# Where the third and fourth groups' queries are made in the second attention block

## The edit

The second block's loop is entered with the sums of groups 0 to 2, the norms of 0 to 2, and the queries of groups 0 and 1; group 1's stack is made in unit 0. Group 2's tokens, queries and stack, and all of group 3's steps, are placed in units 0 to 8 of the tables. The weight splits go from units 3, 4, 5, 6 to 6, 7, 9, 10. The warm-up has 13 matmuls for 12 and waits for the last row written back (s_back) and not for the first group's rows read in (s_got). ScalarE loads the exp table ahead of the block's first steps. The PSUM banks of two tiles and two waits follow.

```diff
-WARM_SUM = 12
+WARM_SUM = 13
...
 PE_QUERIES (second block)
-              [(-1, "tokens", 0), (-1, "queries", 0), (-1, "tokens", 1), (-1, "tokens", 2), (-1, "queries", 1),
-               (-1, "stack", 0), (-1, "tokens", 3), (-1, "queries", 2), (-1, "stack", 1), (0, "queries", 3),
-               (1, "stack", 2), (3, "stack", 3)]]
+              [(-1, "tokens", 0), (-1, "queries", 0), (-1, "tokens", 1), (-1, "stack", 0), (-1, "queries", 1),
+               (0, "stack", 1), (0, "tokens", 2), (2, "queries", 2), (4, "stack", 2), (6, "tokens", 3),
+               (7, "queries", 3), (8, "stack", 3)]]
 ACT_QUERIES (second block)
-               [(-1, "tokens", 0), (-1, "keys", 0), (-1, "high", 0), (-1, "tokens", 1), (-1, "high", 1),
-                (-1, "tokens", 2), (-1, "stack", 0), (-1, "tokens", 3), (-1, "high", 2), (-1, "stack", 1),
-                (0, "high", 3), (1, "stack", 2), (2, "stack", 3)]]
+               [(-1, "tokens", 0), (-1, "high", 0), (-1, "tokens", 1), (-1, "stack", 0), (-1, "high", 1),
+                (0, "stack", 1), (0, "tokens", 2), (1, "high", 2), (3, "stack", 2), (5, "tokens", 3),
+                (6, "high", 3), (7, "stack", 3)]]
 DVE_QUERIES (second block)
                [(-1, "sum", 0), (-1, "sum", 1), (-1, "norm", 0), (-1, "sum", 2), (-1, "norm", 1),
-                (-1, "sum", 3), (-1, "norm", 2), (-1, "norm", 3), (-1, "low", 0), (-1, "low", 1),
-                (-1, "stack", 0), (-1, "low", 2), (-1, "stack", 1), (0, "low", 3), (1, "stack", 2),
-                (2, "stack", 3)]]
+                (-1, "low", 0), (-1, "norm", 2), (-1, "stack", 0), (-1, "low", 1), (0, "stack", 1),
+                (1, "sum", 3), (2, "low", 2), (3, "norm", 3), (3, "stack", 2), (6, "low", 3), (7, "stack", 3)]]
...
-WEIGHT_TURNS = [[6, 7, 8, 9], [3, 4, 5, 6]]
+WEIGHT_TURNS = [[6, 7, 8, 9], [6, 7, 9, 10]]
...
+        def tokens_bank(a, g):
+            return (BR, BND)[g % 2] if a == 0 else (BR, BND, BR, BR)[g]
+
+        def queries_bank(a, g):
+            return (BY, BMX, BY, BND if a == 0 else BY)[g]
...
             for a in range(2):
+                if a == 1:
+                    load_table(ACT.Exp, 2 + a)
                 query_steps(a, -1)
-                load_table(ACT.Exp, 2 + a)
+                if a == 0:
+                    load_table(ACT.Exp, 2 + a)
... attend(a, u), u == 0
-                    pe.wait_ge(s_qstA, GROUPS * (a + 1))
-                    pe.wait_ge(s_qstD, GROUPS * (a + 1))
+                    if a == 0:
+                        pe.wait_ge(s_qstA, GROUPS)
+                        pe.wait_ge(s_qstD, GROUPS)
... project(a, g)
+                if a == 1 and g == 0:
+                    pe.wait_ge(s_qstA, 2 * GROUPS)
+                    pe.wait_ge(s_qstD, 2 * GROUPS)
... tokens_in(a, g)
+                if a == 1 and g == 3:
+                    pe.wait_ge(s_qstA, GROUPS + 3)
+                    pe.wait_ge(s_qstD, GROUPS + 3)
...
-            pe.wait_ge(s_got[0], 16)
+            pe.wait_ge(s_back[0], 16 * E * SC)
             warm_up(WARM_SUM)
             attention(1)
```

More of the change, by code:

```diff
@@ L719, in attention_input @@
                 if a == 0:
-                    act.activation(dst, ps[:, tokens_bank(g), 0:GQ], ACT.Identity, scale=col[:, V_GAMMA:V_GAMMA + 1],
+                    act.activation(dst, ps[:, tokens_bank(a, g), 0:GQ], ACT.Identity, scale=col[:, V_GAMMA:V_GAMMA + 1],
                                    bias=col[:, V_BETA:V_BETA + 1]).then_inc(s_inT, 1)
                 else:
-                    act.copy(dst, ps[:, tokens_bank(g), 0:GQ]).then_inc(s_inT, 1)
+                    act.copy(dst, ps[:, tokens_bank(a, g), 0:GQ]).then_inc(s_inT, 1)
             def high_queries(a, g):
@@ L732, in high_queries @@
                     act.wait_ge(s_q, GROUPS + g + 1)
-                    act.activation(qhi[:, g % 2, :], ps[:, queries_bank(g), 0:GQ], ACT.Identity,
+                    act.activation(qhi[:, g % 2, :], ps[:, queries_bank(a, g), 0:GQ], ACT.Identity,
                                    bias=col[:, V_BQ:V_BQ + 1]).then_inc(s_qhi, 1)
@@ L958, in _, with queries @@
                          next_keys=next_keys)
-            def queries(g):
+            def queries(a, g):
                 at = GQ * (g % (GROUPS // B))
@@ L965, in queries, with low_queries @@
                     dve.wait_ge(s_qlo, g - 1)
-                dve.tensor_tensor(q32[:, g % 2, :], ps[:, queries_bank(g), 0:GQ], cst[:, C_COS + at:C_COS + at + GQ], ALU.mult)
-                dve.tensor_tensor(ropeb[:, g % 2, :], ps[:, queries_bank(g), GQ:2 * GQ], cst[:, C_SIN + at:C_SIN + at + GQ],
+                dve.tensor_tensor(q32[:, g % 2, :], ps[:, queries_bank(a, g), 0:GQ], cst[:, C_COS + at:C_COS + at + GQ], ALU.mult)
+                dve.tensor_tensor(ropeb[:, g % 2, :], ps[:, queries_bank(a, g), GQ:2 * GQ], cst[:, C_SIN + at:C_SIN + at + GQ],
                                   ALU.mult).then_inc(s_rope, 1)
-            def low_queries(g):
+            def low_queries(a, g):
                 dve.wait_ge(s_qhi, GROUPS + g + 1)
@@ L973, in low_queries @@
                     dve.wait_ge(s_qrep, GROUPS + g - 1)
-                dve.scalar_tensor_tensor(out=qlo[:, g % 2, :], in0=ps[:, queries_bank(g), 0:GQ], scalar=col[:, V_BQ:V_BQ + 1],
+                dve.scalar_tensor_tensor(out=qlo[:, g % 2, :], in0=ps[:, queries_bank(a, g), 0:GQ], scalar=col[:, V_BQ:V_BQ + 1],
                                          in1=qhi[:, g % 2, :].bitcast(F32), op0=ALU.add, op1=ALU.subtract)\
@@ L1084, in query_steps @@
                     elif name == "rotated":
-                        queries(g)
+                        queries(a, g)
                     elif name == "low":
-                        low_queries(g)
+                        low_queries(a, g)
                     elif name == "stack":
@@ L1353, in tokens_in @@
                     pe.wait_ge(s_krepsb, a + 1)
-                transposed(tokens_bank(g), lambda k: norm[:, GT * g + k, :], GT).then_inc(s_inTp, 1)
+                if a == 1 and g == 3:
+                    pe.wait_ge(s_qstA, GROUPS + 3)
+                    pe.wait_ge(s_qstD, GROUPS + 3)
+                transposed(tokens_bank(a, g), lambda k: norm[:, GT * g + k, :], GT).then_inc(s_inTp, 1)
             def project_q(a, g):
@@ L1362, in project_q @@
                     pe.wait_ge(s_rope if a == 0 else s_qlo, g - 1 if a == 0 else GROUPS + g - 1)
-                last = pe.matmul(ps[:, queries_bank(g), 0:GQ], weight(f"q{a}"), q, start=True, stop=True)
+                last = pe.matmul(ps[:, queries_bank(a, g), 0:GQ], weight(f"q{a}"), q, start=True, stop=True)
                 if a == 0:
-                    last = pe.matmul(ps[:, queries_bank(g), GQ:2 * GQ], weight("q0p"), q, start=True, stop=True)
+                    last = pe.matmul(ps[:, queries_bank(a, g), GQ:2 * GQ], weight("q0p"), q, start=True, stop=True)
                 last.then_inc(s_q, 1)
```

## The computation

```python
    x = x + _L0_xattn_ref(_layernorm(x, axis=-1), ctx_1024, ...)
    x = x + _L0_ffn_ref(_layernorm(x, axis=-1), ...)      # top 2 of 8 experts, rows summed by weight
    x = x + _L1_xattn_ref(_layernorm(x, axis=-1), ctx_1024, ctx_1024, ...)
    x = x + _L1_ffn_ref(_layernorm(x, axis=-1), ...)
# _L1_xattn_ref
        Q = (x_q @ W_Q + b_Q).reshape(B, L, H, dk).transpose(0, 2, 1, 3)
        scores = jnp.einsum('bhld,bhsd->bhls', Q, K) / jnp.sqrt(jnp.float32(dk))
        attn = jax.nn.softmax(scores, axis=-1)
        ctx = jnp.einsum('bhls,bhsd->bhld', attn, V)
```

## The kernel as it stood

| | |
|---|---|
| median of 3 runs | 318.28 us (314.73 to 318.83) |
| profiled execution: its own time | 316.38 us |
| profiled execution: span | 314.6 us |
| PE busy | 236.8 us (75%) |
| DVE busy | 156.8 us (50%) |
| POOL busy | 143.1 us (45%) |
| ACT busy | 115.8 us (37%) |
| mean granted TensorE clock | 0.882 |

### One profiled run, no edit

How to read it: one execution, slowest core, us unless ns; L and a number is a source line. 1 busy time by engine, 2 the same in 40 slices (tenths; PEclk the granted TensorE clock), 3 DMA queues, 4 the chain that set the end, 5 groups by cost and what they waited for, 6 DMA issues and landing times.

```text
span 314.6 us, 5311 instructions
## 1 busy us (share of the span) xinstructions
PE 236.8 (75%) x1952; PEld 191.6 (61%) x1952; DVE 156.8 (50%) x503; ACT 115.8 (37%) x202; POOL 143.1 (45%) x203
## 2 busy tenths in 40 slices
PE   2877699998935369999962988899988059999800
PEld 2646666766623348999962665466556049999700
DVE  1985455486575354243222865478885123333105
ACT  4024456765402023444400167976611105342100
POOL 5634710881544531364661500780657613665620
PEclk9997999999975556999995899999989769999965
DMA  7999990200100135000014930200001052010115
GB/s 230 291 204 378 248 193 0 70 3 0 36 17 18 34 92 145 22 23 21 23 43 133 342 139 2 67 2 2 25 27 35 29 159 67 18 37 23 33 36 173
DMA packets 26962, 27.07 MB, mean 86 GB/s; under 512 B 3208, under 2 KB 23987, under 8 KB 26677
## 3 DMA queue, kind: packets, MB, share of 16 engines
q1 hardware_dynamic: 23941, 21.64, 25.7%
q0 software_dynamic: 2560, 4.08, 4.0%
q10 hardware_dynamic: 432, 0.98, 1.0%
HBM read 16.82 MB, written 10.79 MB: 88 GB/s over the span
## 4 chain that ended last, share of the span: by engine, by line
PE 37%; issue 24%; DVE 19%; DMA 6%; ACT 6%; POOL 5%; another core or an unknown queue 2%; SPq 1%; POOLq 0%; DVEq 0%; ACTq 0%
PE ps L1442 7%; PE ps L1224 6%; PE ps L1431 5%; PE ps L1201 5%; DVE stats L793 2%; DMA xres<-x 2%; PE ps L1207 2%; DMA xe<-back 2%; PE ps L1176 2%; ACT probT L669 2%; DMA sent<-hidk,slotu 2%; PE ps L1156 2%; DVE norm L1030 1%; PE ps L1344 1%
## 5 line engine op out<-in xcount | busy, mean ns | idle before, releaser
L573 POOL DMA_INDIRECT back<-probT,pairu x48 | 46.6, 970 | 37.9 <-DVE probT L1001 16.1
L1442 PE MATMUL ps<-w,hT 128*128 128x128 f32 (+1 forms) x384 | 46.0, 275 | 1.3 <-issue 0.9
L1442 PEld LDWEIGHTS ps<-w,hT 128*128 128x128 f32 (+1 forms) x384 | 44.4, 183 | 2.1 <-issue 1.3
L1156 PE MATMUL ps<-blank,identr 128*128 128x256 f32 x90 | 30.0, 497 | 19.4 <-DMA sent<-hidk,slotu 11.1
L669 ACT ACTIVATE probT<-ps 77x1024 f32<-77x1024 f32 x32 | 32.7, 1020 | 24.7 <-PE ps L1207 16.8
L527 POOL DMA_INDIRECT sent<-hidk,slotu x32 | 32.0, 1000 | 20.2 <-DVE slotu L898 11.6
L542 POOL TENSOR_TENSOR w1lo<-hT,w1hi 128x256 fp32r<-128x256 f32 x32 | 23.7, 748 | 34.7 <-ACT w1hi L642 32.8
L1156 PEld LDWEIGHTS ps<-blank,identr 128*128 128x128 f32 x90 | 22.1, 256 | 24.5 <-issue 12.1
L814 DVE TENSOR_REDUCE peak<-ps 128x8 fp32r<-128x616 f32 x32 | 25.4, 794 | 23.0 <-PE ps L1176 22.7
L1201 PE MATMUL ps<-qst,kst 100*78 100x256 f32 x128 | 29.2, 300 | 4.1 <-ACT qst L652 3.4
L706 ACT ACTIVATE hT<-ps 128x321 f32<-128x321 f32 x32 | 13.8, 441 | 33.9 <-PE ps L1431 33.0
(11 more groups left out here) (166 smaller groups left out, 454.5 us busy)
## 6 DMA issues: line engine op xcount, KB each, us to landing
sent<-blank SPq DMA_DIRECT2D x16, 193.5 KB, 8.9
xe<-sent SPq DMA_DIRECT2D x16, 193.5 KB, 4.0
back<-blank SPq DMA_DIRECT2D x16, 128.0 KB, 5.2
hT<-w1b SPq DMA_DIRECT2D x4, 512.0 KB, 5.9
w<-w2b SPq DMA_DIRECT2D x1, 2048.0 KB, 12.6
xe<-back SPq DMA_DIRECT2D x8, 256.0 KB, 3.3
hT<-w1d SPq DMA_DIRECT2D x4, 512.0 KB, 5.7
w<-w2d SPq DMA_DIRECT2D x1, 2048.0 KB, 11.8
```

What stands on the lines that cost most here:

```text
L573: pool.indirect_dma_start(back[m], bass.IndirectOffsetOnAxis(ap=pairu[0:n, e, c:c + 1], axis=0), ye[0:n, e, c, :], None, bounds_check=NPAI ...
L1156: pe.matmul(ps[:, bank, 0:GQ], ident, blank[:, 0:2, 0:D], start=True, stop=True)
L1442: last = pe.matmul(ps[0:n, 6 + k % 2, c * P:(c + 1) * P], hT[:, e % 2, f, c * P:c * P + n], w2[:, e, f, :], start=(f == 0), stop=(f == FC ...
```

## Timing with the edit

Run time went up by 2.4%.

The changed kernel takes 325.31 us (median of 10 runs, 321.77 to 326.75); the kernel before, run again beside it, 318.56 us. The ratio is 1.0243, 95% interval 1.0186 to 1.0300: slower, and whether by over 2% the interval leaves open. The forecast was 317.9 us, 314.0 to 321.0.

The account below looks back on a forecast made before the run. Bound by a VectorE and TensorE chain ahead of the second block's loop, by TensorE inside it. Terms -3.1 - 0.5 - 0.6 + 3.2 + 0.6 = -0.4 us gave about 317.9 us, range 314.0 to 321.0.

Parts of the forecast that it names:

- the loop would be entered earlier: Second block's start: earlier warm-up, fewer sums and norms ahead of the queries; first exp near 185.4 for 188.50, 3.1 us gained.
- the loop gives much of it back: Second block's attention loop: most of the 3.1 us gained at the first exp is lost again.
- moved TensorE work: Stacks of groups 2 and 3, a transpose, a projection and the fourth sum fall into full units: 3.2 us lost.
- the emptied first units: The second loop's first units are free of the two stacks: 0.5 us gained.
- units 3 to 5 freed of weight copies: Weight copies of 1.05 us leave these units of the second loop, where they cost 0.2 each: 0.6 us gained.
- the copy in unit 10: Second loop: a weight copy beside a copy that the router waits for costs about 0.6 us.
- Nothing behind the attention changes: After the second block's attention: the change adds or saves no time there.
- The rival named in the forecast: In-order lists make engines wait for each other, 0.5 us for each of eight moved steps: 322 us; no chance of its own.

## Afterwards

### Why the prediction was wrong

The measured outcome, 325.31 us for 318.56 (ratio 1.0243, 1.0186 to 1.0300), has one main cause: TensorE's granted clock fell from 2.4 to 1.2 GHz at 214 us, in unit 11 of the second block's loop, and stayed there for 34 us. The fall follows waits of TensorE around the first group's router step, which come from the new units of the weight splits. In the changed kernel they are of ScalarE's making, 0.49 and 1.11 us; with the new units alone, put into the kernel before, they are 0.50, 0.54 and 0.50 us, and the middle one stands behind VectorE and GpSimd, which has the other half of the splits. Two runs show it from both sides: the new weight units alone cost 4.4% (ratio 1.0437, 1.0279 to 1.0594) and halve the clock at the same step; two matmuls whose result nobody reads, put into the gap of 1.11 us of the changed kernel, keep the clock up and bring the time to that of the kernel before (1.0001, 0.9956 to 1.0046), though nothing else got ready sooner. Both ran on a second chip; the changed kernel itself was measured on the first alone. What it is about these waits that takes the clock is not shown: in the changed kernel waits of 0.65 and 0.87 us between 183 and 189 us took nothing, and the two matmuls brought more matmul work as well as an end to the idling.

Point by point:

- That the loop would be entered earlier was right, and a little more than forecast: the first exp came 3.88 us earlier for the 3.1 forecast.
- That the loop gives much of it back was right in kind. By step the sum had +3.2 for moved TensorE work, -0.5 for the emptied first units, -0.6 for units 3 to 5 freed of weight copies and +0.6 for the copy in unit 10: +2.7. Measured from the first exp to the exp of unit 11: 27.37 us before, 29.43 after, +2.06.
- The step that failed is the last term of that sum, the weight copy in unit 10 "beside a copy that the router waits for", priced at 0.6 us. The wait was foreseen, and its length about right (1.11 us for 0.46). Its price was taken as the length of the wait. With it the clock went, and from unit 11 to unit 15 the loop took 17.56 us for 10.23, 7.33 more; with the gap filled that stretch took 10.27.
- "Nothing behind the attention changes" failed too: from the last exp to the end it takes 92.2 us for 88.5. The router steps of the later groups still ran at half speed, until 248 us; the transfer of the last rows to the second experts, on the chain of waits, started 28.6 us behind the last exp for 25.4. That these 3.2 us are the clock's too is likely, but no run splits them.
- The rival named in the forecast, 0.5 us for each of eight steps and 322 us, was not what happened. Before unit 11 the engines lost less to each other than the sum had, not more. No term and no rival had the granted clock in it, though the row of the clock in the profile before shows slices at half speed.

The new order itself was not to blame. With the old weight units put back in the changed kernel, the stretch from unit 11 to unit 15 took 10.2 us in one trace and 10.7 in another, for 17.56 with the new units and 10.23 before the change. The two times of that kernel are not clear: 319.59 us beside 320.25 on one chip, 316.27 beside 312.26 on another, without intervals. So as far as these runs show, the new order with a held clock is about as fast as the old one. The loop gives nearly all of the gain back: from the first exp to that of unit 11 it took 30.20 and 30.21 us with the old weight units in the changed kernel, for 27.37 before. From the landing of the first rows to that exp it took 43.65 and 44.72 us, for 44.98 and 44.81 in two traces of the kernel before, and 42.98 in the changed kernel. What is left of the lead, 0.1 to 2.0 us, shows in no ratio; one part of why is told in the last section, the rest is open.

The same splits in units 6 to 9 were worse, 332.93 us beside 320.25: there GpSimd's half of them delayed the first group's norm, and TensorE stood still for 2.63 us in front of the fall. These medians have no interval.

The Trainium skill, "TensorE: Matmul & The Clock Gate", Part 1, says that the clock is one of two states, 1.2 or 2.4 GHz, and depends on how busy TensorE has been of late. The trace agrees on the two states: 1.00 or 0.50 in every stretch that lies to one side of a change. Work alone didn't bring the clock down: with the gap filled TensorE was busy 9.89 of 10 us in 196 to 206 us, and it held. But the busy time of the profile didn't bring it back either: at 10.00 of 10 us, in 216 to 226 us of the changed kernel, it stayed at 0.50.

### What to carry to other kernels

Price a new wait of TensorE not by its length alone but also by what the granted clock may do behind it: here a wait of 1.11 us for 0.46, with one of 0.49 just ahead, stood in front of 11 us of loss (7.3 to the end of the loop, 3.7 behind it). The price is a risk and not a rule, as other waits of nearly that size took no clock. When work moves to another unit of a pipelined loop, look at where TensorE already waits (here the router's transpose, copy and small matmuls), and keep the work off every engine of that chain there, GpSimd's share too; or fill the wait with matmuls that nobody reads. Two of them left the router's matmuls at the same distance from the exp before (2.79 us for 2.80), and with them the kernel was level with the one before the change (1.0001), where without them it was 2.4% slower on another chip.

### What the runs showed of the hardware that was not expected

- Half speed can outlast full work. In the changed kernel TensorE was busy 10.00 of 10 us in 216 to 226 us and 13.20 of 14 us in 226 to 240, and the clock stayed at 0.50 all the way. It came back at about 248 us, after some 10 us in which matmuls of 128x256 that nobody reads filled the waits; whether they brought it back is not shown.
- No long standstill was needed. In front of the falls in the loop stood waits of 0.49 and 1.11 us in one kernel, of 0.50, 0.54 and 0.50 in another, of 2.63 in a third, and 0.46 in a fourth. The same lengths also stood without a fall: the kernel before had waits of 0.46 us at the same steps and kept the clock, and the changed kernel had waits of 0.65 and 0.87 us between 183 and 189 us and kept it. What sets them apart no run here shows.
- The earlier warm-up doesn't keep the clock safe either. In the changed kernel it was full from 176 us on, and the first exp came 13.5 us behind the first rows. With the gap filled, on another chip, the warm-up ended at 172.6, waits of 0.50, 0.46 and 0.87 us followed, and the clock was 0.53 in 176 to 179 us; the first exp came 14.6 us behind the rows. That is 1.1 us more. With the old weight units in the changed kernel, on the third chip, the clock was 0.50 in 180 to 182 us, and the first exp came 14.5 us behind the rows. The lines of the trace of the run with the gap filled:

```profile
173.11 0.44 PE L1163 MATMUL ps<-identr,norm 128*128 128x128 f32 x2 [0.50 <-DVE norm L808]
174.01 0.70 PE L1375 MATMUL ps<-inT,sqw 128*128 128x256 f32 x2 [0.46 <-ACT inT L722]
175.57 0.69 PE L1163 MATMUL ps<-identr,norm 128*128 128x128 f32 x2 [0.87 <-DVE norm L808]
```

- One kernel's time differs more from run to run than its medians do by chip: the kernel before had medians of 318.56, 312.26 and 320.25 us on the three chips, and on the second chip alone single runs from 309.64 us (mean clock 0.885) to 331.66 (0.81).
